# A rebuilt beginning, and last maxima alternated with first exponentials, in a four-layer graph attention kernel

**Trace summary.** One profiled execution on the slowest core, in us unless ns is written; L12 is line 12 of the kernel. 1 busy time (PEld: TensorE's weight loads), 2 busy tenths in 40 slices (PEclk: granted clock), 3 DMA queues, 4 the chain that ended last, 5 costly groups with the idle time before them and its releaser, 6 DMA issues.

```text
span 383.0 us, 9914 instructions
## 1 busy us (share of the span) xinstructions
PE 357.6 (93%) x4161; PEld 315.7 (82%) x4161; DVE 284.6 (74%) x686; ACT 222.2 (58%) x257; POOL 89.2 (23%) x85
## 2 busy tenths in 40 slices
PE   8948999988997999999999999999999999999990
PEld 8838989954443777769999999999999999999990
DVE  1199998878899999997635313356878978979985
ACT  1399998557878789884000000014989829789400
POOL 8440475144000000000000000122113552115721
PEclk9999999999999899999999999999999999999996
DMA  7999900000000000000000000000000000000000
GB/s 143 115 105 108 92 3 2 3 0 2 0 0 3 2 2 0 3 2 2 3 3 2 2 3 2 3 3 2 2 3 2 0 2 3 2 3 2 14 15 27
DMA packets 5355, 6.50 MB, mean 17 GB/s; under 512 B 384, under 2 KB 5120, under 8 KB 5248
## 3 DMA queue, kind: packets, MB, share of 16 engines
q0 software_dynamic: 4352, 4.20, 11.6%
q1 hardware_dynamic: 960, 1.68, 1.5%
HBM read 17.93 MB, written 0.52 MB: 48 GB/s over the span
## 4 chain that ended last, share of the span: by engine, by line
PE 78%; DVE 9%; ACT 6%; issue 5%; POOL 1%; POOLq 0%; DVEq 0%; ACTq 0%
PE psum L1504 26%; PE psum L1735 22%; PE psum L1711 8%; PE psum L1743 6%; PE psum L1744 6%; PE psum L1424 4%; ACT prob L492 4%; PE psum L1479 2%; PE psum L1752 1%; DVE prob L877 1%; PE psum L1410 1%; DVE prob L1030 1%; PE psum L1432 1%; DVE prob L874 1%; DVE prob L1012 1%
## 5 line engine op out<-in xcount | busy, mean ns | idle before, releaser
L1504 PE MATMUL psum<-prob 128*128 128x195 bf16 x1536 | 142.1, 251 | 5.9 <-POOL prob L381 3.3
L1504 PEld LDWEIGHTS psum<-prob 128*128 128x128 fp8e4 x1536 | 135.1, 97 | 10.0 <-DVE prob L999 3.7
L492 ACT ACTIVATE prob<-r_row,sd 128x1024 int8<-128x1024 f32 x96 | 101.6, 1137 | 0.7 <-DVE sd L991 0.7
L1735 PE MATMUL psum<-val,prob 128*128 128x128 f16 x1536 | 87.5, 218 | 0.4 <-DVE val L850 0.4
L1735 PEld LDWEIGHTS psum<-val,prob 128*128 128x128 f16 x1536 | 86.5, 97 | 0.8 <-DVE val L850 0.6
L364 POOL TENSOR_TENSOR rstd<-v,powers 128x4 f32<-128x4 f32 x12 | 14.3, 1196 | 197.7 <-DVE v L779 197.5
L1743 PE MATMUL psum<-adj,hide 128*128 128x512 fp8e4 x128 | 49.1, 384 | 4.4 <-DVE prob L877 2.0
L444 ACT ACTIVATE xT<-psum 64x512 f32<-64x512 f32 x12 | 7.0, 586 | 77.5 <-PE psum L1410 77.5
L1744 PE MATMUL psum<-r_row 72*128 72x512 bf16 (+1 forms) x128 | 49.1, 384 | 0.0
L372 POOL TENSOR_TENSOR prob<-adj,prob 128x512 int32<-128x512 int32 x24 | 33.4, 1398 | 48.8 <-DVE prob L1012 48.8
L835 DVE TENSOR_REDUCE e<-psum 128x256 f32<-128x512 f32 x12 | 8.3, 691 | 43.9 <-PE psum L1735 43.9
(11 more groups left out here) (119 smaller groups left out, 384.4 us busy)
## 6 DMA issues: line engine op xcount, KB each, us to landing
adj<-adj_t POOLq DMA_DIRECT2D x16, 256.0 KB, 21.6
xT<-x_turned SPq DMA_DIRECT2D x1, 512.0 KB, 5.3
x<-x_rows SPq DMA_DIRECT2D x1, 512.0 KB, 8.7
out_rows<-x SPq DMA_DIRECT2D x4, 128.0 KB, 1.7
wts<-weights SPq DMA_DIRECT2D x1, 69.0 KB, 6.7
wts<-weights SPq DMA_DIRECT2D x1, 32.5 KB, 2.0
```

The lines of the kernel that those rows point to most:

```text
L492: act.activation(signs[:, gs, jt, :], r_row[:, gs, :], ACT.Sign, bias=sd[:, al, jt, 1:2]).then_inc(signs_ready, 1)
L1504: last = pe.matmul(pair_sums(n)[:, t, m, :], mask[m][:, g, jt, i * PART:(i + 1) * PART], upper[al][:, jt, m].rearrange("p k f -> p (k f)") ...
L1735: last = pe.matmul(product_sums(k, q), prob16[:, g, jt, a, q * PART:(q + 1) * PART], val16[:, (n + 1) % 2, jt, 0:HALF], start=(q == 0 and ...
```

**Old kernel.**

- median of 3 runs: 384.72 us (384.7 to 386.25)
- profiled execution, its own time: 384.79 us
- its span: 383.0 us
- TensorE busy: 357.6 us, 93%
- weight loads busy: 315.7 us, 82%
- VectorE busy: 284.6 us, 74%
- ScalarE busy: 222.2 us, 58%
- GpSimd busy: 89.2 us, 23%
- mean granted clock: 0.988
- chain that ended last, by engine: PE 78%; DVE 9%; ACT 6%; issue 5%; POOL 1%

**Reference program.**

```python
def _L0_gnn_ref(inputs, adj, W, a):          # _L2 is the same; _L3 has NEG_SLOPE 0.01, MASK_FILL -1e12
    Wh = inputs @ W
    e = (Wh @ a_src)[:, None] + (Wh @ a_dst)[None, :]
    e = jnp.where(e > 0, e, ALPHA * e)                   # ALPHA 0.2
    scores = jnp.where(adj > 0, e, NEG_BIG)
    return jax.nn.elu(jax.nn.softmax(scores, axis=1) @ Wh)

def _L1_gnn_ref(h, adj, w_k, w_q):
    h = h - h.mean(axis=-1, keepdims=True)
    h = h / jnp.maximum(jnp.linalg.norm(h, axis=-1, keepdims=True), EPS)
    a_att = jax.nn.softmax((h @ w_k) @ (h @ w_q).T / jnp.sqrt(jnp.float32(8)), axis=-1)
    a = adj.astype(jnp.float32) * a_att
    a = a / a.sum(axis=-1, keepdims=True)
    result, fact = a, 1.0
    for i in range(2, 4):
        a = a @ a
        fact = fact * i
        result = result + a / fact
    return result @ h

x = _layernorm(x + _L0_gnn_ref(x, adj, L0_W, L0_a))      # x is (2048, 64), adj is (2048, 2048) int32
x = _layernorm(x + _L1_gnn_ref(x, adj, w_k, w_q))
x = _layernorm(x + _L2_gnn_ref(x, adj, L2_W, L2_a))
x = _layernorm(x + _L3_gnn_ref(x, adj, L3_W, L3_a))
```

**Change tried.** At the beginning, the turned input is loaded in two halves on two queues, the adjacency loads are issued only once both have landed, and the load of the input rows waits for the fourth adjacency unit. The warm-up matmuls are bf16 with 512 columns and start after one memset; ten more stand ahead of the first mask matmul. The row on every partition comes from one fp32 matmul per group, with a broadcast weight column against the turned input, and no longer waits for the values' projections or VectorE. One of four shift terms is dropped, the lengths' power is split from the norm's, and the orders of work in the first layer are rearranged: more last pieces on VectorE, more masks on GpSimd, the hiding of adjacency units divided anew. In layer 1 the last four maxima alternate in PSUM banks with the first four score pairs, and the orders up to the end of the first product follow that.

```diff
-    WARM = 12
+    THREE_FROM = 8
...
+        dense = sb("dense", [PART, PART], BF16)
...
-        xT_loaded = sem("xT_loaded")
+        xT_loaded = [sem(f"xT_loaded{n}") for n in range(2)]
...
-        HIDDEN_BY_ACT = tuple(range(1, UNITS, 2))
+        HIDDEN_BY_ACT = (1, 2, 4, 5, 7, 8, 10, 11, 13, 14)
...
+        def load_turned(engine, half):
+
+            gs = slice(2 * half, 2 * half + 2)
+            engine.dma_start(xT[0:F, gs, :], xT_in.rearrange("f (g i) -> f g i", g=NG)[:, gs, :]).then_inc(xT_loaded[half], 16)
+
         @block.sync
         def _(sp):
             sp.dma_start(wts[:, 0:LW], weights_in[:, 0:LW]).then_inc(w0_loaded, 16)
-            sp.dma_start(xT[0:F, :, :], xT_in.rearrange("f (g i) -> f g i", g=NG)).then_inc(xT_loaded, 16)
+            load_turned(sp, 0)
             sp.dma_start(wts[:, LW:], weights_in[:, LW:]).then_inc(w_loaded, 16)
+            sp.wait_ge(adj_loaded[3], 16)
             sp.dma_start(x[:, :, :], x_in.rearrange("p (t f) -> p t f", f=F)).then_inc(x_loaded, 16)
             for g in range(NG):
...
-            pool.tensor_tensor(rstd[:, b, :, :], v[:, b, :, :], powers[:, 0:2, :], ALU.pow).then_inc(rstd_ready, 1)
+            pool.tensor_tensor(rstd[:, b, 1, :], v[:, b, 1, :], powers[:, 1, :], ALU.pow).then_inc(length_ready, 1)
+            pool.tensor_tensor(rstd[:, b, 0, :], v[:, b, 0, :], powers[:, 0, :], ALU.pow).then_inc(rstd_ready, 1)
...
+            pool.wait_ge(zeroed, 1)
+            pool.affine_select(out=ident[:, :], in_=ident[:, :], compare_op=ALU.not_equal, fill=1.0,
+                               base=0, pattern=[[-1, PART]], channel_multiplier=1).then_inc(ident_ready, 1)
+            for half in range(2):
+                pool.wait_ge(xT_loaded[half], 16)
             for u in range(UNITS):
                 pool.dma_start(unit(adj, u), adj_in[u].rearrange("p (g t i) -> p g t i", g=2, t=2),
                                max_dma_last_dim=8192).then_inc(adj_loaded[u], 16)
-                if u == 0:
-                    pool.wait_ge(zeroed, 1)
-                    pool.affine_select(out=ident[:, :], in_=ident[:, :], compare_op=ALU.not_equal, fill=1.0,
-                                       base=0, pattern=[[-1, PART]], channel_multiplier=1).then_inc(ident_ready, 1)
 
             pool.wait_ge(wnorm_ready, 1)
             pool.tensor_tensor(w_norm2[:, 1:NL], w_norm[:, 1:NL], powers[:, 2, 0:NL - 1], ALU.pow).then_inc(wnorm_ready, 1)
             pool.wait_ge(wnorm_ready, 2)
             pool.tensor_scalar(shift[:, 1:NL, 0], w_norm2[:, 1:NL], LENGTH_BOUND, 1e-6, ALU.mult,
                                ALU.add).then_inc(bound_ready, 1)
-            last_piece(pool, 0, 0)
-            last_piece(pool, 0, 1)
             last_piece(pool, 0, 2)
-            masks_pool(pool, 0, 8, 14)
+            masks_pool(pool, 0, 8, 16)
             length_norm_pool(pool, 0)
-            masks_pool(pool, 0, 14, 15)
             split_rows(pool, 0)
...
+        MIXED = 4
+        IN_BANKS = ([("max", n) for n in range(2 * NT - MIXED)]
+                    + [use for n in range(MIXED) for use in (("pair", n), ("max", 2 * NT - MIXED + n))]
+                    + [("pair", n) for n in range(MIXED, 2 * NT)])
+
+        def bank_of(kind, n):
+            i = IN_BANKS.index((kind, n))
+            if i < 2 * NT + MIXED:
+                return (4, 0, 2)[i % 3]
+            rest = [(4, 0, 2)[m % 3] for m in range(i) if m < 2 * NT + MIXED and m % 3 != 1][-2:]
+            return rest[(n - MIXED) % 2] if n < THREE_FROM else (*rest, 6)[(n - THREE_FROM) % 3]
+
+        def wait_bank(engine, kind, n):
+            i = IN_BANKS.index((kind, n))
+            before = [use for use in IN_BANKS[:i] if bank_of(*use) == bank_of(kind, n)]
+            if not before and bank_of(kind, n) == 6:
+                engine.wait_ge(mT_ready, NG)
+            elif not before:
+                engine.wait_ge(pair_read, PAIRS - 2 + i)
+            else:
+                wait_read(engine, *before[-1])
+
+        def wait_read(engine, kind, n):
+            if kind == "max":
+                wait_max_read(engine, n)
+            else:
+                engine.wait_ge(exp_done, n + 1)
+
         def max_pair(n):
-            bank = (4, 0, 2)[n % 3]
+            bank = bank_of("max", n)
             return psum[:, bank:bank + 2, :]
...
+            load_turned(act, 1)
             act.wait_ge(consts_ready, 1)
             act.activation(mx[:, 0, 0:1], cst[:, 0:1], ACT.Exp)
             spread_act(act, 0, 0)
             spread_act(act, 0, 1)
-            signs_act(act, 0, 0, 1)
+            signs_act(act, 0, 0, 2)
+            spread_act(act, 0, 2)
             first_scales_act(act)
-            spread_act(act, 0, 2)
-            signs_act(act, 0, 1, 2)
+            signs_act(act, 0, 2, 3)
             spread_act(act, 0, 3)
-            signs_act(act, 0, 2, 9)
+            signs_act(act, 0, 3, 16)
+            exp_act(act, 0, 0)
             hide_act(act, 1)
-            signs_act(act, 0, 9, 13)
-            exp_act(act, 0, 0)
-            signs_act(act, 0, 13, 16)
-            hide_act(act, 3)
+            hide_act(act, 2)
+            hide_act(act, 4)
             hide_act(act, 5)
             hide_act(act, 7)
+            hide_act(act, 8)
             exp_act(act, 0, 1)
-            hide_act(act, 9)
+            hide_act(act, 10)
             turned_act(act, turn_at("h", 0), 0)
             hide_act(act, 11)
+            hide_act(act, 13)
...
-            for n in range(24, 30):
-                max_act(act, n)
+            max_act(act, 24)
+            max_act(act, 25)
             turned_max_act(act, 0)
+            max_act(act, 26)
+            max_act(act, 27)
+            exp_pair_act(act, 0)
+            max_act(act, 28)
+            exp_pair_act(act, 1)
+            max_act(act, 29)
+            exp_pair_act(act, 2)
             max_act(act, 30)
-            exp_pair_act(act, 0)
+            part_pair_act(act, 1)
             turned_max_act(act, 1)
-            exp_pair_act(act, 1)
+            exp_pair_act(act, 3)
             turned_max_act(act, 2)
-            part_pair_act(act, 1)
-            for n in range(2, 5):
-                exp_pair_act(act, n)
+            exp_pair_act(act, 4)
             part_pair_act(act, 3)
...
-            factors = ((1.0 - slopes[al], 0.0), (slopes[al] - 1.0, RAISED), (-slopes[al], 0.0), (-1.0, RAISED))
+            factors = ((slopes[al] - 1.0, RAISED), (-slopes[al], 0.0), (-1.0, RAISED))
...
+            dve.memset(dense[:, :], 1.0).then_inc(dense_ready, 1)
             dve.memset(ones[:, :], 1.0)
             dve.memset(cst[:, 0:1], 0.0)
             dve.memset(cst[:, 1:2], LN_PART_SCALE)
...
             sd_dve(dve, 0, 0)
             sd_dve(dve, 0, 1)
             sd_dve(dve, 0, 2)
-            later_weights_dve(dve)
             sd_dve(dve, 0, 3)
             dmax_dve(dve)
+            shift0_dve(dve)
+            masks_dve(dve, 0, 0, 1)
+            later_weights_dve(dve)
+            second_dve(dve, 0, 0, 1)
+            values_in_pieces(dve, 0, 0, 0)
             bounds_dve(dve)
-            shift0_dve(dve)
-            later_shifts_dve(dve)
-            masks_dve(dve, 0, 0, 1)
-            values_in_pieces(dve, 0, 0, 0)
+            values_in_pieces(dve, 0, 0, 1)
             values_in_pieces(dve, 0, 1, 0)
             values_in_pieces(dve, 0, 2, 0)
-            values_in_pieces(dve, 0, 0, 1)
+            values_in_pieces(dve, 0, 3, 0)
+            last_piece(dve, 0, 0)
             values_in_pieces(dve, 0, 1, 1)
             values_in_pieces(dve, 0, 2, 1)
-            values_in_pieces(dve, 0, 3, 0)
-            second_dve(dve, 0, 0, 1)
+            last_piece(dve, 0, 1)
             values_in_pieces(dve, 0, 3, 1)
+            masks_dve(dve, 0, 1, 2)
+            last_piece(dve, 0, 3)
+            second_dve(dve, 0, 1, 2)
+            masks_dve(dve, 0, 2, 4)
...
+            max_parts_dve(dve, 0)
+            max_dve(dve, 23)
+            max_dve(dve, 25)
             join_max_dve(dve, 1)
-            max_dve(dve, 23)
+            join_max_dve(dve, 2)
+            max_dve(dve, 26)
             turned_max_dve(dve, 1)
-            join_max_dve(dve, 2)
-            max_dve(dve, 25)
-            max_parts_dve(dve, 0)
+            max_dve(dve, 27)
             max_parts_dve(dve, 1)
-            max_dve(dve, 26)
+            part_pair_dve(dve, 0)
+            max_dve(dve, 28)
+            rest_pair_dve(dve, 0)
+            max_dve(dve, 29)
             turned_max_dve(dve, 2)
-            max_dve(dve, 27)
             max_parts_dve(dve, 2)
-            for n in range(28, 31):
-                max_dve(dve, n)
-            part_pair_dve(dve, 0)
+            max_dve(dve, 30)
             max_dve(dve, 31)
-            rest_pair_dve(dve, 0)
+            rest_pair_dve(dve, 1)
+            part_pair_dve(dve, 2)
             join_max_dve(dve, 3)
...
+        def warm_pe(pe, count, bank):
+
+            for n in range(count):
```

(184 more changed lines are left out.)

221 lines of the change are left out of this document (92 added, 129 removed).

**Predicted.** Bounds: at the beginning a chain through TensorE, VectorE and ScalarE, at the end of layer 1's maxima the turn between jobs, TensorE close to full between. 384.7 - 4 - 2.7 = 378.0 us, range 373.5 to 382.5.

**After the run.** Faster: a run takes 1.1% less time than it did.

The changed kernel took 381.02 us (median of 4, 379.86 to 382.02) beside 385.49 us for the kernel before: a ratio of 0.989, 95% interval 0.9854 to 0.9926. In a later comparison on another occasion the same kernel took 378.86 us beside 386.19, a ratio of 0.9823 (0.9797 to 0.9849). The two intervals do not meet, so the same program moves by more than half a per cent between comparisons, and smaller differences between two variants can't be read from medians here.

The account below looks back on a forecast made before the run.

Parts of the forecast that it names:

- the beginning gives 4 us: Kernel's beginning: first mask matmul 3 us earlier, the following ones gain about 1 us more; about 4 us in all.
- the 3 us forecast: First mask matmul: starts at about 22.5 us instead of 25.46, 3 us earlier.
- the mechanism is the row made by one matmul: Beginning: the row needs only input half and projected weights, one fp32 matmul of 512 columns, taken at 1.1 us.
- the 10 forecast: Beginning: rows and values start near 5 us instead of 7.34, and the signs near 10.
- The old start of the signs: Kernel before: first sign at 16.18 us, because the second row copy waits for 16 value matmuls, VectorE copies and transposes.
- a chain on VectorE: Beginning: values, maximum, shift and pieces remain a chain on VectorE, so the first mask matmul gains less than the signs.
- the later adjacency costs nothing: First layer: adjacency starts some 3 us later, but its units are consumed later than they land, at no cost.
- the turn gives 2.7 us: End of layer 1's maxima: alternation gains 2.7 us from a 2.0 us wait and up to 1.7 us of clock.
- The rival that both gains are given back: Later adjacency holds first-layer masks and VectorE, with more pieces, gives back both gains: 387 us; chance of slower 0.05.

**Why the direction and size held, and which steps did not.**

**Main cause.** The gain comes from the new beginning together with the first layer's new orders. With these and the old turn from maxima to exponentials (the beginning alone, in what follows) the kernel took 379.17 and 380.64 us in two comparisons, ratios of 0.9839 and 0.9867 to the kernel before; the full change took 381.02 and 378.86 us, 0.989 and 0.9823. The alternation of the last maxima with the first exponentials, put alone into the kernel before, gave a ratio of 0.9975 (0.9958 to 0.9993).

The traces show the same in three sections of the span. The first ends at the 21st of the 512-column adjacency matmuls of layer 1's scores, which the kernel before reached at 92.88 us; eight profiled executions with the new beginning, of the change and its variants, reached it 3.8 to 5.2 us earlier, the change itself 4.5 and 4.1 us earlier (88.35 and 88.77). The second holds the turn and ends at the 513th of the 1,536 matmuls of the middle products: 115.5 us before, 115.7 and 114.0 us in the two profiles of the change. The third, all that follows, took 174.6 us in every profile.

**Forecast: the beginning gives 4 us.** This held, and the term was, if anything, small: the beginning alone gave 5.6 us between the medians of both comparisons (384.74 - 379.17 and 386.19 - 380.64), and 6.1 and 5.3 us between the means; its two profiled executions were 4.9 and 5.2 us ahead at the end of the first section. In the first profiled execution of the change the mask matmuls started 2.4 us earlier (23.06 for 25.46 us), near the 3 us forecast, and the 256th of the first layer's 512 ran 3.8 us earlier (47.41 for 51.24).

**Forecast: the mechanism is the row made by one matmul, at the 1.1 us of the four transposes.** This step failed. The signs did start 5.8 us earlier, at 10.38 us (near the 10 forecast, though the row itself started at 6.18 and not near 5, after 0.65 us of waiting for the turned input), but the gain doesn't hang on them. With the transposes put back into the change the kernel took 380.03 us, a ratio of 0.985; with the row matmul alone in the kernel before it took 387.21 us, 1.0045, slower. The price was mis-sized because the clock was overlooked: the four row matmuls took 1.09, 1.67, 2.01 and 2.07 us, as the full clock of the first microseconds after the new warm-up gave way to the half clock, while the four transposes take 1.11 us at half clock. The windows of the kernel before print a granted clock of 1.00 for its first 28 us, but its own rows tell otherwise: sixteen value matmuls in 3.68 us, where eight take 1.00 us at the full clock. The old start of the signs was also put down to too little: ahead of the second row's transposes TensorE had 24 value matmuls and not 16, another 1.97 us.

**What within the beginning carries the gain.** Each of these could be taken out with the ratio still between 0.985 and 0.988, inside the spread of the change's own two ratios, so that a worth of a microsecond could hide in any of them: the row matmul (0.985), the ten warm-up matmuls ahead of the mask matmuls (0.9855), the gate on the adjacency loads (0.988). What is left is the early bf16 warm-up with the halved load, after which the first values run at full clock, and the new orders: the shift and first mask ahead of the later weights on VectorE, two of GpSimd's last pieces moved to VectorE, two units of signs ahead of the first scales, and the other new orders of the first layer. These were not tried apart, and how the gain divides between them stays open.

The rows point at the pieces. The forecast had them as a chain on VectorE, but in the kernel before the 3.31 us that TensorE waited ahead of the first mask matmul ended on GpSimd's last pieces, three of them in 4.98 us, and with the row matmul alone that wait stood there again. In the change the last piece ahead of the mask matmuls is VectorE's, started 1.0 us earlier and done in 0.69 us for GpSimd's 1.66 apiece. That is an account of 2.0 of the 2.4 us by which the mask matmuls start earlier, worked out from these rows and not tested by a run (the kernel before, the change, the row matmul alone):

```profile
23.27 4.98 POOL L381 TENSOR_TENSOR prob<-prob 128x520 f32<-128x520 f32 x3 [4.22 <-DVE prob L1003]
...
22.23 0.69 DVE L391 TENSOR_TENSOR prob<-prob 128x520 f32<-128x520 f32 x1
...
27.65 4.08 PE L1513 MATMUL psum<-prob 128*128 128x195 bf16 x24 [2.36 <-POOL prob L381]
```

**Forecast: the later adjacency costs nothing, since its units are consumed later than they land.** Wrong as a reading, with no cost that shows. VectorE waited 3.4 us for adjacency units, and the last one landed at 51.7 us, where the loads of the kernel before ended between 46 and 48. With the loads issued at once the waits were gone, but the span of 378.2 us lies between the 378.7 and 377.4 of the change's two profiles; ScalarE's signs and copies then made up the chain of waits. An execution of the new beginning that started its mask matmuls 2.2 us earlier than the change waited 4.6 us for the adjacency and kept 0.7 us by the first scores. That fits an arrival of the adjacency that bounds what a still earlier start can bring; no run tested it.

**Forecast: the turn gives 2.7 us, out of a wait of 2.0 us and 1.7 us of clock.** This step failed. The wait of the first product did go. In its place came 0.9 to 1.0 us of waiting for the parts of the turned maxima, and TensorE's waits for VectorE's maxima were 2.7 us, where they were 2.0 in the kernel before and 1.3 with the new beginning and the old turn. The clock was not gained in the first profile but lost elsewhere: the stretch of 3.4 us at half clock, worth 1.7 us, stood at 124 us in the kernel before, at 90 us in the first profile of the change, and at 85 us with the alternation alone. From the 21st 512-column adjacency matmul (88.35 us in the first profile) to the 513th of the 1,536 matmuls of the middle products (204.04 us) TensorE needed 114.0 us in each of three executions of the change or a variant of it that had no such stretch there, and 115.3 to 115.7 us in the three that had one; with the old turn and one stretch, before and in two executions of the new beginning alone, it needed 114.9 to 115.5 us. So a kernel with the alternation needs about 1 us less there in an execution that keeps the clock, and up to 0.7 us more in one that doesn't. How much of the 1 us is the order and how much the missing stretch isn't shown, as no profiled execution has the old turn without a stretch. Over 8 and 10 timed executions the two kernels' means are 380.0 and 379.9 us.

**The sum.** 378.0 us was forecast, 381.02 measured, and 378.86 in the second comparison. In the first profile the beginning gave 4.5 us and the turn took 0.2, so what is missing is the turn's 2.7 us. In the second they gave 4.1 and 1.5 us, and that the total comes out near there is luck in part: that execution had no half-clock stretch between 25 and 370 us, which the alternation doesn't ensure. The rival that both gains are given back was not seen, though its first half, masks held by the adjacency, was real.

**What to carry to other kernels.**

Before pricing an operation of the first microseconds, work out the clock from the rows: the same instruction's duration there and later tells it, even where the granted clock has no record. An fp32 matmul of 512 columns that "replaces" four transposes replaced 1.1 us by 2.0 at half clock. When a chain's start is pulled forward, look for the transfer that arrives next behind it, since it can take back part of the lead: of 2.2 us at the first mask matmul 0.7 were left at the first scores here. And a gap that ends in a half-clock stretch can't be booked as wait plus clock: removing the gap removes the wait, while the stretch may still come elsewhere, as it did in three of six profiled executions of the change and its variants.

**What the runs showed of the hardware that was not expected.**

The place of the half-clock stretch is not fixed by the program. The same changed kernel had it at 90 us in one profiled execution (0.83 in the window from 90 to 100) and not at all between 25 and 370 us in another, with TensorE busy 9.30 of 10 us in that window both times. A kernel whose program is the same as that of before up to 107 us had it at 85 us where the other had it at 124. The Trainium skill, page "TensorE: Matmul & The Clock Gate", section "What's actually happening", says of the cold matmuls at a kernel's start that "it's run-variable"; here the full clock after the warm-up lasted 3.4 us in one execution of the new beginning and 6.8 us in another, and the mask matmuls started at 22.95 us in the first and at 20.84 us in the second. By the first scores 0.3 us of that lead was left (70.56 and 70.26 us). The stretch at 90 us made more: 115.7 us for 114.0 over the same matmuls of one program, over a third of the 4.5 us under study.
